# Reordering the start of a fused attention and FFN kernel, splitting one wait and one regrouping, and moving three weight-mixing products to float32r passes

**Profiler page.** The page is one execution under the profiler, slowest core; times in us unless marked ns, Lnnn a source line. Parts: engine busy times, 40 slices in busy tenths (PEclk is TensorE's granted clock), DMA queues, the critical chain, the costliest instruction groups (busy, mean ns, idle before and its releaser), DMA issues.

```text
span 351.6 us, 8063 instructions
## 1 busy us (share of the span) xinstructions
PE 345.4 (98%) x2811; PEld 320.4 (91%) x2811; DVE 229.7 (65%) x635; ACT 84.4 (24%) x169; POOL 110.9 (32%) x84
## 2 busy tenths in 40 slices
PE   7999999999999999999999999999999999999996
PEld 6789889999899999989899998989999898999895
DVE  5878997847565674756568475655847565583543
ACT  5325460402213040221304022130402213030210
POOL 4345027132242413224241322424132242411110
PEclk9999999999999999999999999999999999999999
DMA  6968545324242433414252251424225142502202
GB/s 222 363 181 251 115 152 118 87 82 88 95 77 86 103 82 88 107 58 84 79 111 78 85 111 60 82 74 111 83 86 110 55 87 76 106 5 80 42 30 91
DMA packets 41319, 35.87 MB, mean 102 GB/s; under 512 B 16400, under 2 KB 33368, under 8 KB 41304
## 3 DMA queue, kind: packets, MB, share of 16 engines
q1 hardware_dynamic: 38516, 29.82, 33.4%
q10 hardware_dynamic: 2788, 5.85, 5.0%
HBM read 17.65 MB, written 9.46 MB: 77 GB/s over the span
## 4 chain that ended last, share of the span: by engine, by line
PE 90%; DVE 5%; SPq 1%; DMA 1%; issue 1%; ACT 1%; POOL 0%; ACTq 0%; DVEq 0%; POOLq 0%
PE ps_c L1267 16%; PE ps_y L1206 8%; PE ps_z L1335 7%; PE ps_z L1392 7%; PE ps_z L1391 7%; PE ps_z L1396 7%; PE ps_z L1344 7%; PE ps_z L1336 7%; PE ps_y L1250 6%; PE ps_s L1224 4%; PE ps_s L1235 2%; PE ps_t L1352 2%; SPq L364 1%; DMA xg<-x_sb 1%; DVE a_lo L863 1%
## 5 line engine op out<-in xcount | busy, mean ns | idle before, releaser
L548 POOL TENSOR_TENSOR c_lo<-c_sb,c_hi 128x1024 fp32r<-128x1024 f32 x15 | 36.0, 2399 | 126.6 <-ACT c_hi L729 120.0
L1267 PE MATMUL ps_c<-toep_sb,xg 128*128 128x128 f32 x512 | 64.4, 278 | 0.4 <-DMA xg<-x_sb 0.4
L1267 PEld LDWEIGHTS ps_c<-toep_sb,xg 128*128 128x128 f32 x512 | 59.9, 191 | 1.7 <-DMA xg<-x_sb 0.5
L1335 PE MATMUL ps_z<-a_hi,c_hi 128*128 128x264 f32 x224 | 60.0, 300 | 0.0
L517 POOL TENSOR_TENSOR kT<-yT,qk 128x512 f32<-128x512 f32 (+1 forms) x32 | 32.2, 1027 | 79.0 <-DVE yT L880 79.0
L1336 PE MATMUL ps_z<-a_lo,c_hi 128*128 128x264 f32 x224 | 56.6, 283 | 0.0
L1060 DVE TENSOR_TENSOR o_sb<-ps_z,x_sb 128x512 f32<-128x512 f32 x30 | 20.7, 691 | 49.2 <-PE ps_z L1396 49.2
L1391 PE MATMUL ps_z<-b_hi,zt_hi 128*128 128x512 f32 x112 | 43.7, 390 | 0.0
L1392 PE MATMUL ps_z<-b_lo,zt_hi 128*128 128x512 f32 x112 | 43.7, 390 | 0.0
L1336 PEld LDWEIGHTS ps_z<-a_lo,c_hi 128*128 128x128 f32 x224 | 42.3, 189 | 0.0
L1335 PEld LDWEIGHTS ps_z<-a_hi,c_hi 128*128 128x128 f32 x224 | 42.2, 188 | 0.0
(11 more groups left out here) (192 smaller groups left out, 570.1 us busy)
## 6 DMA issues: line engine op xcount, KB each, us to landing
out<-o_sb SPq DMA_DIRECT2D x31, 256.0 KB, 2.0
xg<-x_sb SPq DMA_DIRECT2D x121, 64.5 KB, 2.5
x_sb<-in_x SPq DMA_DIRECT2D x15, 512.0 KB, 3.5
a_raw<-in_a_t ACTq DMA_DIRECT2D x4, 528.0 KB, 6.4
b_raw<-in_b_t ACTq DMA_DIRECT2D x4, 512.0 KB, 6.1
bias_bc<-bias_d SPq DMA_DIRECT2D x31, 64.0 KB, 3.2
wk<-in_pair_w SPq DMA_DIRECT2D x2, 256.0 KB, 4.6
toep_sb<-in_toep ACTq DMA_DIRECT2D x1, 512.0 KB, 4.1
```

The source lines that it names most:

```text
L548: nc.gpsimd.tensor_tensor(c_lo[:], c_sb[:], c_hi[:].bitcast(F32), ALU.subtract).then_inc(clo_rdy, 1)
L1267: last = nc.tensor.matmul(ps_c[j][:, g * P:(g + 1) * P], xg[:, j, g, k:k + M], toep_sb[:, g, k, :], start=(k == 0), stop=(k == 1))
L1335: nc.tensor.matmul(bank, c_hi[:, q, :], a_hi[:, q, cols], start=(q == 0), stop=False)
```

**Old kernel.**

| What | us |
|---|---|
| Time, median of 3 | 353.46 (353.09 to 353.98) |
| The profiled execution's own time | 353.48 |
| Its span in the profile | 351.6 |
| TensorE (PE) busy in it | 345.4 |
| VectorE (DVE) busy | 229.7 |
| PE busy from 0 to 10 us | 7.41 |
| PE busy from 10 to 60 us | 49.51 |
| PE busy from 340 to 352 us | 8.84 |
| First pair: PE idle ahead of its first product with `m_lo` | 0.31 |
| Third pair: PE idle ahead of `m_product` (waits for `attnT`) | 0.22 |
| First pair: `attn_out` waits for `vb` by DMA | 0.73 |

**Computes.**

```python
# x: (32, 64, 1024); all arrays float32
def cond(x, e):            # eight kernels mixed per sample
    h = gelu(e @ W0 + b0); h = gelu(h @ W1 + b1)
    att = softmax(h @ W2 + b2)                       # (32, 8)
    agg_w = einsum('bk,koi->boi', att, weight)       # (32, 64, 64)
    return einsum('boi,bih->boh', agg_w, x) + (att @ bias_k)[:, :, None]

def attn(x):               # 4 heads of 256, tokens are the 64 rows
    Q, K, V = xh * q_bind, xh * k_bind, xh * v_bind
    a = where(causal, sigmoid(Q K^T / sqrt(256) * 4), 0)
    return a V

def cond2(x, c):           # grouped conv, 4 groups, 9 taps, plus a context bias
    return conv1d(x, w) + (c @ c_weight.T)[:, :, None] + fside

def ffn(x):                # 64 experts of rank 8, top 16
    gate = softmax over the top 16 of (x @ Wq.T) @ keys.T, 0 elsewhere
    z = (x @ A.T) * gate   # (.., 512)
    return (z @ B.T) * 2

x = x + attn(cond(x, cond_128))
x = x + ffn(cond2(x, cond_128))
```

**Patch.**

- `agg`: all products but the first are three float32r passes. Their low and high parts are new: `att_hi` on ScalarE, `att_lo` on VectorE, `pm_hi` and `pm_lo` on GpSimd, stored in the space of `b_hi`.
- First pair: `m_lo` is made in two halves of two heads, and `attn_x` waits for the first half, then for the second. Half of the copies to `wn_sb` and `wt_sb` of the first pair are ScalarE's.
- Third pair (the first step with an FFN): `masked` makes `attnT` ahead of the gating of `z`; its bias part (`cprod`, `cvec`) comes after all four `b_low`, and `attn_out` of all heads after that. Before, two heads stood between the second and the third `b_low`.
- A part of one `a_low` piece goes from VectorE to GpSimd; the load of the last piece of `a` is issued later.
- Last pair: 15 of the 32 regrouping transfers are issued by ScalarE in place of SyncE.

```diff
@@ block.sync, regroup
-                    for g in range(1 if is_second(pair) and j else G):
+                    for g in range(1 if (is_second(pair) or is_last(pair)) and j else G):
@@ block.gpsimd
             x_round(0)
+            kernels = pm[:, cm["wk_t"].start:cm["wk_n"].stop]
+            pool.wait_ge(pm_in, 16)
+            pool.wait_ge(wt0_rdy, 2)
+            nc.gpsimd.tensor_copy(pm_hi, kernels).then_inc(pm_hi_rdy, 1)
...
                 if is_first(a):
+                    pool.wait_ge(pm_hi_rdy, 1)
+                    nc.gpsimd.tensor_tensor(pm_lo, kernels, pm_hi.bitcast(F32), ALU.subtract).then_inc(pm_lo_rdy, 1)
+                    pool.wait_ge(c_step, 1)
                     x_round(1)
                     x_rest_second()
                 if is_second(a):
                     pool.wait_ge(c_step, 3)
-                    a_low(0)
+                    a_low(0, slice(0, 2))
                     bind_k((1, 0))
+                    a_low(1, slice(2, 3))
                 if is_first(f):
-                    pool.wait_ge(c_step, 5)
+                    pool.wait_ge(attn_rdy, 3)
@@ block.scalar
+            act.wait_ge(cond_dve, 5)
+            nc.scalar.activation(att_hi, att16[:], ACT.Copy).then_inc(att_hi_rdy, 1)
             act.dma_start(toep_sb[:], toep).then_inc(toep_in, 16)
-            for i in range(1, PIECES):
+            for i in range(1, PIECES - 1):
                 a_load(i)
...
-                if is_first(f):
+                if is_first(f) or is_last(c):
                     regroup_rest(c)
...
                 if is_first(a):
+                    act.wait_ge(wkc_rdy, 2)
+                    nc.scalar.activation(wn_sb[0][S:P, S:P], wkc[S:P, 1], ACT.Copy).then_inc(wn0_rdy, 1)
+                    agg_out(0, 0)
                     x_third_load()
-                    agg_out(0, 0)
...
+                    a_load(PIECES - 1)
                     agg_out(1, 0)
@@ block.vector
-                for lo in ((0,), (0, S))[form]:
-                    nc.vector.tensor_copy(dst[0][lo:lo + S, lo:lo + S], wkc[lo:lo + S, form]).then_inc(done, 1)
+                nc.vector.tensor_copy(dst[0][0:S, 0:S], wkc[0:S, form]).then_inc(done, 1)
...
+            dve.wait_ge(att_hi_rdy, 1)
+            nc.vector.tensor_tensor(att_lo, att16[:], att_hi.bitcast(F32), ALU.subtract).then_inc(att_lo_rdy, 1)
...
-                qs = slice(i * Q // PIECES, (i + 1) * Q // PIECES)
+                qs = slice(i * Q // PIECES + (i == 1), (i + 1) * Q // PIECES)
... m_low
-                for j in range(2):
+                for heads in (((0, 2), (2, H)) if is_first(pair) else ((0, H),)):
+                    hs = slice(*heads)
+                    for j in range(2):
...
                     router(f)
+                if is_first(f):
+                    masked(a)
+                if f is not None:
+                    gated(f)
                 if is_last(f):
                     final((f[0], 0), 1)
-                if a is not None:
+                if a is not None and not is_first(f):
                     masked(a)
...
                 if is_first(f):
-                    b_low(0)
-                    b_low(1)
+                    for i in range(PIECES):
+                        b_low(i)
+                    bias_part(a)
                 if a is not None:
-                    attn_out(a, range(2))
-                if is_first(f):
-                    b_low(2)
-                    b_low(3)
-                if a is not None:
-                    attn_out(a, range(2, H))
+                    attn_out(a, range(H))
@@ block.tensor, agg
+                whole = (form, j) == (0, 0)
...
+                elif j == 1:
+                    pe.wait_ge(pm_lo_rdy, 1)
+                    pe.wait_ge(att_lo_rdy, 1)
                 for s in range(2):
-                    last = nc.tensor.matmul(bank[:, s * SW:(s + 1) * SW],
-                                            att16[:, (2 * j + s) * CH:(2 * j + s + 1) * CH, :]
-                                            .rearrange("r c b -> r (c b)"),
-                                            pm[:, cm[("wk_t", "wk_n")[form]]], start=True, stop=True)
+                    passes = (((att16, pm[:, cm["wk_t"]]),) if whole else
+                              ((att_hi, pm_hi[:, cols]), (att_hi, pm_lo[:, cols]), (att_lo, pm_hi[:, cols])))
+                    for i, (w, k) in enumerate(passes):
+                        last = nc.tensor.matmul(bank[:, s * SW:(s + 1) * SW],
+                                                w[:, rows, :].rearrange("r c b -> r (c b)"), k,
+                                                start=(i == 0), stop=(i == len(passes) - 1))
@@ block.tensor, attn_x
-                    if (h, i) == (0, 2):
+                    if (h, i) == (0, 2) and is_first(pair):
+                        pe.wait_ge(mlo_first, 2)
+                    if (h, i) == ((2, 2) if is_first(pair) else (0, 2)):
                         wait(pe, mlo_rdy, n * 2 + 2)
```

More of the change, by code:

```diff
@@ L169, in adaln_attn_ffn_kernel @@
         x_third = wk0[:].rearrange("p f s k -> p (f s k)").rearrange("p (h d) -> p h d", h=H)
+        att_hi, att_lo = (b_hi[:, i, 0:CS * CH * B].rearrange("p (k b) -> p k b", b=B) for i in range(2))
+        pm_hi, pm_lo = (b_hi[:, i, 0:2 * SW] for i in (2, 3))
         zt_last = [c_hi[:, i * NT:(i + 1) * NT] for i in range(2)]
@@ L206, in adaln_attn_ffn_kernel @@
         bias0_mm = sem("bias0_mm")
+        pm_hi_rdy = sem("pm_hi_rdy")
+        pm_lo_rdy = sem("pm_lo_rdy")
+        att_hi_rdy = sem("att_hi_rdy")
+        att_lo_rdy = sem("att_lo_rdy")
         bias0_rdy = sem("bias0_rdy")
@@ L239, in adaln_attn_ffn_kernel @@
         mlo_rdy = sem("mlo_rdy")
+        mlo_first = sem("mlo_first")
         xhi_rdy = sem("xhi_rdy")
@@ L529, in bind_k, with a_low @@
                         bind(4 * j, 4).then_inc(k_rdy, 1)
-            def a_low(i):
-                qs = slice(i * Q // PIECES, (i + 1) * Q // PIECES)
+            def a_low(i, qs):
                 pool.wait_ge(a_hi_rdy, i + 1)
@@ L666, in regroup_rest @@
             def regroup_rest(pair):
-                act.wait_ge(x1_rdy, 4)
-                act.wait_ge(c_mm, 2)
+                n = number(pair)
+                act.wait_ge(x1_rdy, n * 2 + 2)
+                act.wait_ge(c_mm, n * 2)
                 for g in range(1, G):
@@ L937, in router, with gated @@
                                         ALU.mult, ALU.mult).then_inc(gate_rdy, 1)
+            def gated(f):
+                n = number(f)
                 wait(dve, gate_rdy, n + 1)
@@ L960, in masked, with bias_part @@
                                                op0=ALU.add, op1=ALU.mult).then_inc(attn_rdy, 1)
+                if not is_third(pair):
+                    bias_part(pair)
+            def bias_part(pair):
+                n = number(pair)
                 if is_first(pair):
@@ L1003, in m_low @@
                 wait(dve, ax_mm, n * 2)
-                for j in range(2):
[L1005 to L1008, removed]
+                for heads in (((0, 2), (2, H)) if is_first(pair) else ((0, H),)):
+                    hs = slice(*heads)
+                    for j in range(2):
+                        rows = slice(j * S, (j + 1) * S)
+                        nc.vector.tensor_tensor(m_lo[rows, hs, rows], ps_s[rows, heads[0] * S:heads[1] * S]
+                                                .rearrange("p (h t) -> p h t", t=S),
+                                                m_hi[rows, hs, rows].bitcast(F32), ALU.subtract
+                                                ).then_inc(mlo_rdy if heads[1] == H else mlo_first, 1)
             def zt_low(pair):
@@ L1176, in agg @@
                 pe.wait_ge(bias0_rdy, 1)
+                whole = (form, j) == (0, 0)
                 if form == 1:
                     pe.wait_ge(wn0_rdy, 2)
+                elif j == 1:
+                    pe.wait_ge(pm_lo_rdy, 1)
+                    pe.wait_ge(att_lo_rdy, 1)
                 for s in range(2):
-                    last = nc.tensor.matmul(bank[:, s * SW:(s + 1) * SW],
-                                            att16[:, (2 * j + s) * CH:(2 * j + s + 1) * CH, :]
-                                            .rearrange("r c b -> r (c b)"),
-                                            pm[:, cm[("wk_t", "wk_n")[form]]], start=True, stop=True)
+                    rows = slice((2 * j + s) * CH, (2 * j + s + 1) * CH)
+                    cols = slice(form * SW, (form + 1) * SW)
+                    passes = (((att16, pm[:, cm["wk_t"]]),) if whole else
[4 more added lines that the diff above has]
+                                                start=(i == 0), stop=(i == len(passes) - 1))
                 last.then_inc(agg_mm, 1)
@@ L1410, in step @@
                     if is_second(f):
-                        pe.wait_ge(a_lo_pool, 1)
+                        pe.wait_ge(a_lo_pool, 2)
                         pe.wait_ge(a_lo_rdy, PIECES - 1)
```

**Estimate beforehand.** TensorE was taken as the bound, busy 345.4 of 351.6 us. Start -0.6, third pair +0.35 and end -0.3 gave about -0.55 us, or 352.9 us; a possibly sooner vb made it 352.8 us, range 351.8 to 353.9 us.

**Effect.** Slower: a run takes 0.51% more time than it did.

The changed kernel takes 354.85 us (median of 7 runs, 354.11 to 356.58), the kernel before 353.25 us (median of 7, 352.82 to 353.98). The ratio is 1.0051, with a 95% interval of 1.0034 to 1.0068: the change made the kernel slower. In a later comparison the same pair gave 355.28 us against 353.81 us, a ratio of 1.0037 (1.0024 to 1.0050). The runs after the change are also more spread than those before.

A forecast was written before the change was run, and what follows sets the result against it.

The forecast's parts named there:

- I count 0.6 us at the first convolution: Start, up to the first convolution: 0.9 us gained on TensorE's own list, of which 0.6 us counted at that convolution.
- If the later load also brings vb in sooner, the start gives back up to 0.5 us more: Start: vb landing sooner through the later load of a's last piece would gain up to 0.5 us more.
- The third pair's order: Third pair: waits of 0.22 and 0.27 us go, but the next y product waits for two attn_out heads; net cost 0.35 us.
- The last pair: End: a second queue lets half of the last regrouping land earlier, saving 0.3 us of a 0.4 us wait.
- The cheaper mixing products: Start: six mixing products changed from float32 to float32r passes give back about 0.45 us on TensorE.
- The way to end slower: First pair: new splits delay yT and wn_sb by 0.6 us, no start gain; third pair costs 0.7 us; 354.6 us.

**Why the prediction was wrong.**

The forecast was 352.8 us, within 0.3% of the time before and rather a little faster; the measured time is 354.85 us, outside its range, and slower by 0.5%.

**The main cause.** The changed kernel requests the last piece of `a` (528 KB) at 20.5 us in place of near 10 us, so it shares the DMA engines with the first pair's regrouping transfers, whose time to landing rises from 3.1 to 4.7 us. In the trace the first convolution waits 0.85 us for them and starts at 27.10 us in place of 26.23 us. That request alone, put into the kernel before, makes it 0.89% slower (356.96 against 353.86 us, interval 0.56 to 1.22%). Taken back alone in the changed kernel, the ratio to the kernel before is 1.0011 (0.9996 to 1.0026), where the changed kernel had 1.0051 and, in a second comparison, 1.0037. Over the ten traces the convolution waited 1.0 to 2.9 us in total in the five where the piece was requested near 20 us, and at most 0.3 us in the five where it was not. That the wait comes from this request is thus shown; how much of the time it is, less so. Two more pairs of kernels differed in this request alone. With two heads of `attn_out` put back between the `b_low`, the early request took 354.94 us and the late one 355.28 us; with the requests for the Toeplitz weights and the third x put back, the early one took 355.85 us and the late one 355.37 us. There other waits filled the time that the convolution no longer lost, 1.6 us for keys in the first of the two early ones and 1.0 us in the second. The Trainium skill ("DMA: Bandwidth & Descriptors", "Issuing engines are not separate DMA queues") states that transfers interleave on the same 16 DMA engines whoever started them; the traces agree: the big one was ScalarE's, and SyncE's small ones slowed with it.

**The step that failed: "I count 0.6 us at the first convolution".** This gain was counted on TensorE's own list, and it is mostly real there: in three of the four traces of kernels that do the same as the changed kernel up to 20 us, the second pair's y product started 0.66 to 0.70 us earlier, and in one trace the scores were done at 25.72 us, before the old start of the convolution. In the fourth, with the request behind the regrouping, it started only 0.03 us earlier. But the convolution's start is set by the last of three things: the scores, the regrouped rows and, through the scores, the bias rows. The prediction named the last two and still let most of the gain pass, and it put the cost of the moved load at nothing. The term came out at -0.6 us forecast against +0.87 us in the trace.

**"If the later load also brings vb in sooner, the start gives back up to 0.5 us more".** The first half is right: the wait of 0.73 us for `vb` went, and `attn_out` started at 19.08 us in place of 19.47 us (19.11 us with the late request alone in the kernel before). The prediction looked at what the moved load left, and not at what it moved into. In the kernel before, the DMA share was 0.27 from 20 to 22 us and 0.61 from 22 to 24 us, but 0.75 and 0.94 in the next two stretches, and it was in these that the changed kernel moved more bytes (375 against 155 GB/s, then 297 against 213), with the DMA engines full.

**The third pair's order, forecast at +0.35 us.** Right in kind and near in size. `cprod` and `cvec` (0.42 us each) moved into a stretch where VectorE has no gap, behind four `b_low`, and the y product waited for two heads. From the third pair's tanh to that product it took 12.17 us in place of 11.89 us, +0.28 us. With the two heads put back between the `b_low`, but `cprod` and `cvec` still ahead of them, it took 12.65 us: TensorE then waited 0.8 us for the last `b_lo`. So putting the heads back does not remove the loss. The 0.76 us over the kernel before is near the 0.84 us of the two operations, which speaks for them as the cause; a kernel with these two alone put back was not run.

**The last pair, forecast at -0.3 us because a second queue takes half of the regrouping.** Right: the wait of 0.36 us ahead of the last convolution products went, and the lag of 1.21 us at its start was 0.8 us at the end. ScalarE issued three of the eight transfers.

**The cheaper mixing products, forecast at 0.45 us for six.** Right for four of them: they took 1.59 us in the timeline in place of 1.89 us. The other two took 1.06 us in place of 1.03 us and gave nothing back, where 0.15 us was counted.

**The range.** The way to end slower was named as new splits on GpSimd and VectorE that delay the first pair until nothing of the start's gain is left, with 0.7 us for the third pair, giving 354.6 us. Those terms add up to less: 353.46 us with nothing from the start, 0.7 us for the third pair and 0.3 us less for the last pair is about 353.9 us. That 354.6 us came near the measured time is luck, as the way was another. A wait can also cost more than its length: in two traces where TensorE had idled for 1.75 and 2.65 us of the 4 us from 26 us on, the granted clock then fell to 0.53 and 0.50 for about 3 us. It does not follow from the idle time alone: with the request behind the regrouping TensorE stood for 2.2 us at a stretch and the clock stayed at 1.00. Of the runs of the changed kernel one in 7 and, in the second comparison, one in 6 had a mean clock of 0.994 or 0.995 and took 356.6 and 357.5 us. Of 47 runs of the kernel before in three sessions none had less than 0.999. The late request alone in the kernel before brought five of seven runs to 0.990 to 0.995. But the early request does not rule it out: one of 11 runs of the changed kernel with that request early had 0.995 and took 356.4 us.

**What stays open.** Why the kernel with the early load does not beat the kernel before by the 0.3 to 0.4 us that the last pair gives. In its trace the first pair's scores take 1.86 us in place of 1.36 us before, the second pair's bias rows come 1 us later than before, and the third pair's order holds the y product back for 0.9 us. Whether the bias rows are late because the Toeplitz weights and the third x are requested 0.6 and 1.0 us later was tried, but the edit also delayed the first pair by 0.65 us (ratios 1.0044 with early load and 1.0035 with late load), and this pair of kernels does not show the gain of the early load either. What the splits of the first pair and the new mixing products do each by themselves was not run.

**What to carry to other kernels.**

When a load is moved out of a busy stretch, look up what is in flight where it lands: a half megabyte that nobody waits for yet can hold up a chain of small transfers that TensorE waits for next. Look some microseconds behind the request too: the load requested at 20.5 us filled the DMA engines from 24 us on. When the request was moved a third time, behind those transfers, it held up the next small ones (2.1 us on a store of 128 KB), so the place to look for is a gap in the dependent transfers, not a later line. And a gain counted on the bottleneck's own list is worth only what the slowest of its other inputs leaves: write down the arrival of each of them at the next join.

**What the hardware showed beyond that.**

- A short stall can be followed by a slow stretch: after waits of 2.9 us and of 1.1 plus 0.6 us, TensorE ran at a granted clock of 0.50 and 0.53, near the lower level of 1.2 GHz. After a wait of 2.2 us in another kernel it stayed at 1.00. The second pair's `m_product` shows it: two records took 1.06 us in the second trace of the changed kernel, in place of 0.60 us in the first.
- The same program met the same collision with very different force: the convolution's wait for `xg` was 1.0 us in one trace of the changed kernel and 2.9 us in the other.
- In the changed kernel the first pair's scores took 1.26 us in its first trace; with the request early or behind the regrouping they took 1.86 and 1.98 us, without a listed wait. The place of the request does not explain this: the kernel with it behind the regrouping does nothing else up to 20 us than the changed kernel, and with the request early and two heads of `attn_out` put back they took 1.32 us. The same work at the same place varies by 0.7 us from trace to trace, as much as the start was forecast to gain, and we do not know why.
